# Normalized tokens and their sum with x1: from VectorE to ScalarE in a fused graph-convolution and mixture-of-experts kernel

## The edit

VectorE no longer forms `normed` and `base`. In step 6 it makes two small tensors of two columns, `rstd_up = rstd + 1` and `shift = -mean * rstd`. ScalarE, ahead of its wait for the hidden product of step 7, forms `normed = rstd * x1 + shift`; after the rounding of expert 7 it forms `base = rstd_up * x1 + shift`. VectorE waits for `base` where it first reads it, in step 2 of the next unit.

```diff
@@ VectorE
+                if e == 0:
+                    v.wait_ge(base_ready, m + 1)
                 so_far = base if e == 0 else acc
...
-            def normalize(m):
-                for h in (0, 1):
-                    at = slice(h * D, (h + 1) * D)
-                    ins = v.tensor_scalar(normed[:, at], x1[:, at], mv[:, 2 * h:2 * h + 1], rstd[:, h:h + 1],
-                                          ALU.subtract, ALU.mult)
-                ins.then_inc(normed_ready, 1)
+            def scales(m):
+                v.tensor_scalar(rstd_up[:, :], rstd[:, :], 1.0, None, ALU.add)
+                v.scalar_tensor_tensor(shift[:, :], mv[:, 0:4:2], -1.0, rstd[:, :],
+                                       ALU.mult, ALU.mult).then_inc(scaled, 1)
...
                 if u == 6 and has_front:
                     scale(m, range(9, SQRT_STEPS))
-                    normalize(m)
+                    scales(m)
                 add_output(m, u)
...
                 hid_low(m, u)
-                if u == EXPERTS - 1 and has_front:
-                    v.wait_ge(normed_ready, m + 1)
-                    v.tensor_tensor(base[:, :], x1[:, :], normed, ALU.add).then_inc(base_ready, 1)
@@ ScalarE
+            def affine(into, scale):
+                for h in (0, 1):
+                    at = slice(h * D, (h + 1) * D)
+                    ins = act.activation(into[:, at], x1[:, at], ACT.Identity,
+                                         bias=shift[:, h:h + 1], scale=scale[:, h:h + 1])
+                return ins
+
             def unit(m, has_front=True):
                 for e in range(EXPERTS):
+                    if e == EXPERTS - 1 and has_front:
+                        act.wait_ge(scaled, m + 1)
+                        affine(normed, rstd).then_inc(normed_ready, 1)
...
                     if e == 2:
                         store_result(m)
+                    if e == EXPERTS - 1 and has_front:
+                        affine(base, rstd_up).then_inc(base_ready, 1)
```

More of the change, by code:

```diff
@@ L121, in build @@
         half, work, rstd = sbuf("half", 2), sbuf("work", 2), sbuf("rstd", 2)
+        shift, rstd_up = sbuf("shift", 2), sbuf("rstd_up", 2)
         ln_mv, ln_rstd, ln_nmr = (sbuf(n, 2 * LN_BUFFERS * LN_TILES) for n in ("ln_mv", "ln_rstd", "ln_nmr"))
@@ L184, in build @@
             "graph_product_done", "front_vector_step", "tokens_normed", "base_ready"))
+        scaled = sem("token_scales_ready")
         tok_t, tok_hi_ready, tok_lo_ready = sem("tokens_transposed"), sem("token_hi_ready"), sem("token_lo_ready")
```

## The program it belongs to

```python
def _layernorm(x, axis=-1, eps=1e-05):
    m = jnp.mean(x, axis=axis, keepdims=True)
    v = jnp.var(x, axis=axis, keepdims=True)
    return (x - m) / jnp.sqrt(v + eps)
...
agg = jax.ops.segment_sum(feat[src], dst, num_segments=N_NODES)   # feat = _layernorm(x)
h = jax.nn.relu((agg + feat) @ weight1)
x = x + h                                                         # x1 in the kernel
...
tokens = _layernorm(x)
logits = tokens @ router_w.T
probs = jax.nn.softmax(logits, axis=-1)
rw, re = jax.lax.top_k(probs, 2)
rw = rw / jnp.maximum(rw.sum(-1, keepdims=True), 1e-12)
combine = jnp.zeros((N, E)).at[jnp.arange(N)[:, None], re].set(rw)
out = tokens
for e in range(8):
    h = jax.nn.gelu(tokens @ w1[e] + b1[e], approximate=False)
    out = out + combine[:, e:e + 1] * (h @ w2[e] + b2[e])
x = x + out
```

## The kernel as it stood

| what | value |
| --- | --- |
| time, median of 3 runs | 2096.19 us (2094.48 to 2096.41) |
| the profiled execution: its own time, its span | 2098.65 us, 2096.8 us |
| busy: PE, DVE, ACT, POOL | 88%, 75%, 37%, 72% of the span |
| chain that ended last, by engine | POOL 51%, PE 23%, issue 18%, DVE 3%, DMA 3% |
| gathers into `arena` (L405) | 1372, of 956 ns; idle before them 459.9 us, of which issue 415.2 us |

### Its profile

The page is one execution under the profiler, slowest core; times in us unless marked ns, Lnnn a source line. Parts: engine busy times, 40 slices in busy tenths (PEclk is TensorE's granted clock), DMA queues, the critical chain, the costliest instruction groups (busy, mean ns, idle before and its releaser), DMA issues.

```text
span 2096.8 us, 54613 instructions
## 1 busy us (share of the span) xinstructions
PE 1847.6 (88%) x13356; PEld 1564.7 (75%) x13357; DVE 1571.8 (75%) x4260; ACT 766.6 (37%) x1600; POOL 1505.7 (72%) x1577
## 2 busy tenths in 40 slices
PE   0036999999999999999999999999989999899899
PEld 0004788888888888878878878778778788778778
DVE  8787787878778777777777777777667767667666
ACT  6754333333333333333333333333323333333334
POOL 7367777777777777777777777777777777777750
PEclk9987999999999999999999999999999999999999
DMA  8865555544445445444444444444444444444430
GB/s 307 298 168 151 146 146 147 144 141 147 140 140 145 141 138 149 140 143 138 138 140 138 138 140 135 135 140 138 137 134 137 138 130 135 136 132 131 133 108 16
DMA packets 211691, 302.81 MB, mean 144 GB/s; under 512 B 90040, under 2 KB 157648, under 8 KB 211664
## 3 DMA queue, kind: packets, MB, share of 16 engines
q0 software_dynamic: 75264, 205.62, 33.7%
q1 hardware_dynamic: 116288, 66.48, 11.1%
q10 hardware_dynamic: 20112, 30.41, 4.2%
HBM read 263.31 MB, written 39.06 MB: 144 GB/s over the span
## 4 chain that ended last, share of the span: by engine, by line
POOL 51%; PE 23%; issue 18%; DVE 3%; DMA 3%; POOLq 1%; ACT 1%; DVEq 0%; SPq 0%; ACTq 0%
POOL arena L405 46%; PE sums L868 6%; POOL raw L405 5%; PE ps_h_even L900 4%; PE ps_h_odd L900 4%; PE ps_y_odd L916 4%; PE ps_y_even L916 4%; DMA arena<-in_x 2%; PE ps_t L942 1%; DVE stats L478 1%; DMA feature_table<-arena 1%; POOLq L390 1%; PE ps_t L952 1%; DVE arena L529 0%; DVE stats L510 0%
## 5 line engine op out<-in xcount | busy, mean ns | idle before, releaser
L405 POOL DMA_INDIRECT arena<-feature_table,idx x1372 | 1311.7, 956 | 459.9 <-issue 415.2
L868 PE MATMUL sums<-arena,onehot 128*128 128x512 f16 x1708 | 441.3, 388 | 110.9 <-DMA arena<-feature_table,idx 52.4
L598 DVE SCALAR_TENSOR_TENSOR onehot<-node_wide,tile_base,dst_f 128x512 f32 x491 | 359.0, 748 | 106.9 <-issue 60.4
L1114 ACT ACTIVATE ps_h_even<-ps_h_even,b_sb 128x256 f32<-128x256 f32 x400 | 162.5, 444 | 534.3 <-PE ps_h_even L900 534.3
L868 PEld LDWEIGHTS sums<-arena,onehot 128*128 x1708 | 157.5, 98 | 267.0 <-issue 153.3
L1114 ACT ACTIVATE ps_h_odd<-ps_h_odd,b_sb 128x256 f32<-128x256 f32 x400 | 162.3, 445 | 519.4 <-PE ps_h_odd L900 516.9
L707 DVE TENSOR_TENSOR hid_lo<-ps_h_odd,hid_hi 128x512 fp32r<-128x512 f32 x200 | 138.1, 690 | 119.0 <-ACT hid_hi L1119 117.3
L707 DVE TENSOR_TENSOR hid_lo<-ps_h_even,hid_hi 128x512 fp32r<-128x512 f32 x200 | 137.5, 688 | 102.0 <-ACT hid_hi L1119 99.9
L900 PE MATMUL ps_h_even<-tok_hi,w_hi 128*128 128x256 f32 x800 | 193.2, 323 | 7.6 <-issue 5.9
L900 PE MATMUL ps_h_odd<-tok_hi,w_hi 128*128 128x256 f32 x800 | 190.3, 319 | 1.0 <-issue 1.0
L723 DVE SCALAR_TENSOR_TENSOR base_acc<-ps_y_even,comb,base_acc 128x256 f32<-128x256 f32 x402 | 174.7, 476 | 11.0 <-DVE comb_parts L701 10.8
(11 more groups left out here) (145 smaller groups left out, 3589.5 us busy)
## 6 DMA issues: line engine op xcount, KB each, us to landing
arena<-feature_table,idx POOLq DMA_INDIRECT x1372
out<-acc_out ACTq DMA_DIRECT2D x51, 256.0 KB
arena<-in_x SPq DMA_DIRECT2D x14, 896.0 KB, 7.9
feature_table<-arena ACTq DMA_DIRECT2D x14, 896.0 KB, 7.6
edge_sums<-staged SPq DMA_DIRECT2D x98, 128.0 KB
self_rows<-feature_table SPq DMA_DIRECT2D x49, 256.0 KB
agg<-edge_sums SPq DMA_DIRECT2D x49, 256.0 KB
x<-in_x SPq DMA_DIRECT2D x49, 256.0 KB
```

What stands on the lines that cost most here:

```text
L405: pool.indirect_dma_start(into, None, table, bass.IndirectOffsetOnAxis(ap=idx[:, c:c + 1], axis=0)).then_inc(row_in[u], 16)
L598: v.scalar_tensor_tensor(onehot[:, bass.ds(at, CHUNKS * P)].rearrange("p (c n) -> p c n", n=P), node_wide[:, 0:P].unsqueeze(1).to_broadcas ...
L868: mm = pe.matmul(sums[:, bass.ds(b, 2 * D)], onehot[:, bass.ds(a + j * P, P)], row, start=(first and j == 0), stop=False, skip_group_check ...
L1114: g = act.activation(ps_h[e & 1][:, f * P2:(f + 1) * P2], ps_h[e & 1][:, f * P2:(f + 1) * P2], ACT.Gelu, bias=b1_sb[:, e * HALVES + f:e * ...
```

## Timing with the edit

Run time stayed within half a per cent, down by 0.14%.

Over 20 runs each, the changed kernel took 2093.76 us (median) against 2096.47 us for the kernel before; the ratio is 0.9986 with a 95% interval of 0.9979 to 0.9992. So it is faster by about 2.7 us, 0.13%.

| stretch of the profiled execution | before | after |
| --- | --- | --- |
| up to the first gather from the table | 115.65 us | 111.89 us |
| first to last gather (2029.18, 2021.19) | 1913.53 us | 1909.30 us |
| last gather to the end (2096.8, 2090.1) | 67.6 us | 68.9 us |

A forecast was written before the change was run, and what follows sets the result against it. The prediction took GpSimd's row gathers to pace the kernel. It added 1.1 us for late tokens at the end to 2096.2 us and took off about 0.3 for GpSimd's waits: 2097.0 us, range 2093.0 to 2101.0.

The forecast's parts named there:

- GpSimd's gathers set the pace, so a lighter VectorE lets nothing start sooner: Whole run: GpSimd waited for matmuls only eight times, 2.4 us together, so cheaper VectorE units let nothing start sooner.
- At best 2.4 us come back, GpSimd's waits for TensorE, of which 0.3 was counted: GpSimd's eight waits for the matmuls that free its slots: up to 2.4 us could return, about 0.3 counted.
- The move of the sum costs nothing, since its result is needed only in the next unit's third step: The sum moved to ScalarE is needed only at the third step towards the next unit's output; cost nothing.
- The tokens (`normed`) come later on ScalarE and cost 1.1 us once, after the last gather: Last front unit, without gathers: tokens end at about 2064.0 us, transposes wanted them at about 2062.9; some 1.1 us lost.
- The two scalings: ScalarE's two scalings that form the tokens after the rounding of expert 6 in the last front unit: 0.89 us.
- the hop from TensorE to ScalarE: Last front unit, after hidden product 6 ends at 2061.42 us, before the Gelus: about 0.2 us.
- the Gelus and the rounding: ScalarE in the last front unit, ahead of the scalings: two Gelus 0.89 us, the rounding 0.60 us.
- Beside the gathers the late tokens are covered: Units beside gathers: four 382 ns aggregation matmuls ahead of the transposes cover most, the wait for rows the rest.
- Slower because TensorE, running behind up to 600 us, holds the gathers up: Up to about 600 us: 0.5 us lost in each of some twelve units makes about 2103 us; slower 0.14.

## Review

### Why the prediction missed the gain

The forecast was 2097.0 us, 0.8 us slower than the 2096.2 it started from, with 0.80 for a time within 0.2% and 0.06 for faster; measured were 2093.76 us against 2096.47. So the time came out inside the stated range of 2093.0 to 2101.0, but it moved the other way. That it moved by no more than 0.13% is partly luck: two effects of opposite sign were left over, of which the forecast had seen one.

**The main cause.** In the kernel before, VectorE's sum of `x1` and `normed`, which reads both operands from SBUF, lengthened GpSimd's indirect gathers that began while it ran; GpSimd's gathers set the pace, so each delay went into the total. The trace of before has 16 such long gathers after 200 us, 12 in that sum and 4 in the normalizations, 4.1 us longer together than the usual 0.946 us; the trace after has none there, and the time from first to last gather fell from 1913.53 to 1909.30 us. With the sum alone put back on VectorE, 18 long gathers returned, all in the sum, and the time was 2098.76 us, the gain gone (ratio to before 1.0003, 0.9994 to 1.0012). With two further sums of this size in each unit (the eight steps of work on one pair of tiles), the kernel took 2103.39 us with both operands in SBUF and 2094.61 us with one operand in PSUM. Over the six kernels profiled, the time from first to last gather ran from 1909.12 to 1918.54 us; less the extra length of the long gathers after 200 us (0 to 9.3 us) it is 1908.8 to 1909.4 us in all of them.

The page "SBUF — State Buffer" of the Trainium skill, section "Who interferes with whom", says that a VectorE instruction with two SBUF inputs contends with a GpSimd instruction that reads SBUF, and that one with at most one SBUF input, outside VectorE's two-port modes, does not; it names `tensor_scalar` among those that can enter such a mode. The traces agree on the first two: the sums from SBUF held gathers, which take their row numbers from the SBUF tile `idx`, and their twin with an operand in PSUM held none of 51; and the LayerNorm statistics, with one SBUF operand, had 33 gathers begin inside them before, none of them long. The normalizations, a `tensor_scalar`, held 4 of 32 gathers before; that they ran in such a mode no run shows.

**Point by point.**

- *GpSimd's gathers set the pace, so a lighter VectorE lets nothing start sooner.* This is the step that failed. Its first half was right, but it took the length of a gather as given: VectorE's load does not matter, and yet two of its operations lengthened gathers, by 4.1 us together. The page of before held a trace of it that the forecast did not use: gathers into `arena` had a mean of 956 ns, those into `raw` 946, for the same work. About 3 of these 10 ns went away with the change (953 after); the other 7 are eight gathers of the first iteration, all begun inside a subtraction that the change left alone.
- *At best 2.4 us come back, GpSimd's waits for TensorE, of which 0.3 was counted.* Wrong in kind. These waits were 0.3 us each, the usual space between two gathers, and they rose to 10.0 us after the change without costing anything. What came back was 4.2 us of gather time.
- *The move of the sum costs nothing, since its result is needed only in the next unit's third step.* Nothing waited for it, but its move was the gain: with the sum moved and the tokens put back, the kernel took 2094.21 us, ratio 0.9985 to before.
- *The tokens (`normed`) come later on ScalarE and cost 1.1 us once, after the last gather.* Right: in the last unit with a front part, from the end of the hidden product of expert 6 to the start of that of expert 7, it was 1.95 us before and 3.14 after, and the whole end grew by 1.3 us. With the tokens put back on VectorE it was 1.96 us again. The size came out so near because errors cancelled. The two scalings took 1.09 us for a forecast 0.89, since one took 589 ns and the Gelu of that shape, which gave the price, 444. But the hop from TensorE to ScalarE took 0.02 us, where the forecast had 0.2, which no run shows; the Gelus and the rounding took 1.33 us for 1.49; and before the change the transposes began 1.30 us after product 6, not about 1.5.
- *Beside the gathers the late tokens are covered.* Right in effect: the transposes waited for ScalarE in 32 units, 7.7 us together, and TensorE's wait for gathered rows fell from 52.4 to 36.4 us over the whole span, while GpSimd lost nothing.
- *Slower because TensorE, running behind up to 600 us, holds the gathers up.* It did not happen: GpSimd's idle time apart from its wait for the table was 462.7 us in both kernels.

So the sum of the forecast, +1.1 - 0.3 us, should have been +1.3 - 4.2 us.

### What to carry to other kernels

When an engine that issues indirect gathers sets the pace, look at the length of each of its instructions, not only at its waits: a few that are longer than the rest, always beside the same operation of VectorE, are a cost that no wait shows. The cure is to move such an operation to ScalarE, as here, or perhaps to let one operand come from PSUM, as the added sums suggest, and not to make VectorE lighter in general. Move first what holds the gathers: here the sum alone brought the gain, and the tokens, moved with it, gave back 0.8 us of gathers and cost 1.2 us at the end. And look at the whole span: in this kernel eight gathers of the first iteration are still 10.1 us too long, beside a subtraction with both operands in SBUF. Whether moving that one brings as much was not tried.

### What the runs showed of the hardware

- A gather is held until a fixed moment of VectorE's operation, so the delay falls with the distance of its start: in the kernel before, gathers that began 0.09, 0.20, 0.31 and 0.39 us into the 0.68 us sum took 1.41, 1.29, 1.18 and 1.11 us. Start distance plus delay over 0.95 us is 0.54 to 0.55 each time, and from 0.53 us on the gathers took 0.94 to 0.97. So the gather is not slowed in proportion.
- The moment grows with the columns of the operation. Start distance plus delay is about 0.28 us for the held gathers of the normalizations (256 columns), 0.55 for the sum (512), and 1.59 to 1.63 for the eight in the first iteration's subtraction (1536 columns, 1.72 us long), where one that began 0.65 us in still took 1.93. That makes an estimate of 1.04 to 1.10 ns for each column. In the normalizations this is not the whole of it: the 21 gathers that began in their first 0.11 us, in the kernel before and in the one with the tokens put back, were not held; why stays open.
- VectorE's two-column operations of the Newton steps also read only SBUF, and gathers that began inside those 160 ns (24 inside the product of `work` and `half` before) took at most 0.96 us. By the estimate above such an operation could hold a gather by some nanoseconds only. Whether many short operations in place of one wide one would avoid the delay was not tried.
- ScalarE's scaling of 128x256 from SBUF to SBUF took 589 ns, its Gelu of the same shape from PSUM to PSUM 443. That the place of the operands makes the difference was not tried by itself.
